# DLRM on one core: the last five tiles gathered by 64 samples, with two of their four dot rounds made a phase earlier

**Profile.** The page is one execution under the profiler, slowest core; times in us unless marked ns, Lnnn a source line. Parts: engine busy times, 40 slices in busy tenths (PEclk is TensorE's granted clock), DMA queues, the critical chain, the costliest instruction groups (busy, mean ns, idle before and its releaser), DMA issues.

```text
span 553.0 us, 10621 instructions
## 1 busy us (share of the span) xinstructions
PE 519.1 (94%) x3216; PEld 442.6 (80%) x3216; DVE 271.0 (49%) x588; ACT 229.3 (41%) x505; POOL 387.6 (70%) x414
## 2 busy tenths in 40 slices
PE   3999789999999999999999989999998999989997
PEld 2788669898989888787888878798887879788886
DVE  7888765354444444353434435344443535344342
ACT  4477545353433524252533424352432425334242
POOL 6777777777777777777777777777777777777100
PEclk9999899999999999999999999999999999989999
DMA  7675743333333333333333333333333333333100
GB/s 160 168 203 132 212 86 55 54 56 55 56 53 57 55 53 56 55 56 54 56 54 55 55 56 56 53 56 55 55 54 57 54 55 55 56 53 53 21 0 2
DMA packets 21192, 37.18 MB, mean 67 GB/s; under 512 B 10912, under 2 KB 12320, under 8 KB 21136
## 3 DMA queue, kind: packets, MB, share of 16 engines
q0 software_dynamic: 13024, 26.70, 30.3%
q1 hardware_dynamic: 7872, 9.61, 6.0%
q10 hardware_dynamic: 240, 0.20, 0.1%
HBM read 36.46 MB, written 0.01 MB: 66 GB/s over the span
## 4 chain that ended last, share of the span: by engine, by line
PE 48%; POOL 31%; issue 12%; DVE 3%; ACT 3%; DMA 3%; DVEq 0%; ACTq 0%
POOL ring L413 31%; PE banks L879 14%; PE banks L823 12%; PE banks L739 6%; PE banks L859 5%; PE turned L757 4%; PE banks L832 3%; DMA ring<-tables,rows 2%; PE banks L841 1%; PE banks L889 1%; PE turned L859 1%; PE banks L798 1%; ACT z_rows L509 1%; ACT z L512 1%; ACT w_top L438 1%
## 5 line engine op out<-in xcount | busy, mean ns | idle before, releaser
L413 POOL DMA_INDIRECT ring<-tables,rows x407 | 386.4, 949 | 126.2 <-issue 120.2
L879 PE MATMUL banks<-w_top,z 128*128 128x512 f32 x744 | 191.5, 403 | 3.0 <-ACT z L512 1.0
L879 PEld LDWEIGHTS banks<-w_top,z 128*128 128x128 f32 x744 | 134.8, 190 | 31.8 <-ACT z L512 5.7
L823 PEld LDWEIGHTS banks<-vecs 128*123 128x123 f32 x1024 | 114.4, 188 | 2.9 <-ACT vecs L444 1.3
L823 PE MATMUL banks<-vecs 128*123 128x104 f32 x1024 | 115.3, 271 | 1.1 <-ACT vecs L444 1.1
L686 DVE COPY dots<-banks 32x208 f32<-32x208 f32 (+1 forms) x128 | 67.7, 529 | 71.7 <-PE banks L823 70.5
L444 ACT ACTIVATE vecs<-turned 128x512 f32<-128x512 f32 (+1 forms) x56 | 56.8, 1014 | 110.5 <-PE turned L757 110.3
L493 ACT ACTIVATE dots<-banks 32x208 f32<-32x208 f32 x128 | 67.9, 530 | 72.5 <-PE banks L823 71.7
L604 DVE COPY vecs<-turned 128x512 f32<-128x512 f32 (+1 forms) x56 | 55.9, 998 | 51.1 <-PE turned L757 50.8
L757 PE MATMUL turned<-ident,ring 128*128 128x128 f32 x407 | 62.9, 275 | 13.3 <-DMA ring<-tables,rows 10.1
L757 PEld LDWEIGHTS turned<-ident,ring 128*128 128x128 f32 x407 | 48.7, 142 | 24.4 <-issue 18.6
(11 more groups left out here) (81 smaller groups left out, 359.7 us busy)
## 6 DMA issues: line engine op xcount, KB each, us to landing
spare<-tables SPq DMA_DIRECT2D x1152, 0.5 KB
ring<-tables,rows POOLq DMA_INDIRECT x407, 3.3
staged<-top_w SPq DMA_DIRECT2D x12, 512.0 KB, 4.0
staged<-bot_w SPq DMA_DIRECT2D x1, 512.0 KB
b_rows<-top_b SPq DMA_DIRECT2D x1, 512.0 KB
w_rows<-top_w SPq DMA_DIRECT2D x1, 512.0 KB
staged<-dense SPq DMA_DIRECT2D x6, 64.0 KB, 2.3
staged<-dense SPq DMA_DIRECT2D x3, 128.0 KB, 4.0
```

Source lines behind the costliest of these rows:

```text
L413: nc.gpsimd.indirect_dma_start(out=ring[:, f, :], out_offset=None, in_=table_rows, in_offset=bass.IndirectOffsetOnAxis(ap=rows[:, k, f:f + ...
L823: last = nc.tensor.matmul(dot_banks[n][0:DOT_ROWS, g // 4, g % 4 * P:g % 4 * P + 4 * TABLES], group.rearrange("p q f -> p (q f)")[:, 0:DOT ...
L879: last = nc.tensor.matmul(C[:, c, :], z0[:, zs, k, :], w_top1[:, k, ws, outputs(c)], start=at == 0, stop=at == len(products) - 1)
```

**Starting point.**

- profiled execution: 554.61 us, span 553.0 us
- TensorE busy (matmuls): 519.1 us, 94%
- VectorE, ScalarE busy: 271.0 us, 229.3 us
- GpSimd busy: 387.6 us, of it 407 gathers 386.4 us, 949 ns each
- idle of GpSimd before gathers: 126.2 us, of it "issue" 120.2 us
- a gather from issue to landing: 3.3 us
- dots, 1024 matmuls 128x104: 115.3 us, 271 ns each
- vecs copies (ScalarE, VectorE): 1014 ns, 998 ns, both shapes of a unit together
- mean granted TensorE clock: 0.992

**Computes.**

```python
x = relu(dense_x @ bot_w0.T + bot_b0)          # 13 -> 512
x = relu(x @ bot_w1.T + bot_b1)                # 512 -> 256
x = relu(x @ bot_w2.T + bot_b2)                # 256 -> 128
ly = vmap(lambda W, idx: W[idx])(emb_W, lS_i)  # 26 rows of 128 for each sample
T = concatenate([x[:, None, :], transpose(ly, (1, 0, 2))], axis=1)
Z = einsum('bid,bjd->bij', T, T)               # 27 x 27 dots
R = concatenate([x, Z[:, _LI, _LJ]], axis=1)   # 128 + 351
z = relu(R @ top_w0.T + top_b0)                # 479 -> 1024
z = relu(z @ top_w1.T + top_b1)                # 1024 -> 1024
p = sigmoid(z @ top_w2.T + top_b2)
```

**Patch.** For tiles 11 to 15 a gather brings two tables' rows for 64 samples in place of one table's rows for 128. Three units of four such gathers (24 tables, first 64 samples) come first, then one unit with the last two tables for all 128 samples, then three units for the other 64 samples. Their row numbers are rearranged once, by a VectorE copy and 16 small transfers early in the run. Dot rounds 0 and 1 of such a tile are made in the phase that gathers it, after its fourth unit; rounds 2 and 3 in the next phase. Phase 11 makes six rounds, phases 12 to 15 make four, the last stretch makes two. One step of the second top layer moves with them: in phases 12 to 15 it is the last but two of its own phase, as ("part", 5), where most phases before have it at the start of the next one, as ("left", 5); only phase 15 had it so before.

```diff
+
+FIRST_BY_64 = 11
+BY_64 = NT - FIRST_BY_64
+PAIRED = TABLES - 2
+UNITS_BY_64 = [(0, 4), (4, 4), (8, 4), (12, 2), (14, 4), (18, 4), (22, 4)]
+NATURAL = 3
+
...
 
-
-PHASE_15 = PHASE[:-1] + [("part", 5), PHASE[-1]]
-LAST = [("left", 6), ("dot", 0), ("dot", 1), ("dot", 2), ("dot", 3), ("left", 7), ("pairs", 0), ("pairs", 1),
+PHASE_64 = [
+    ("left", 6), ("dot", 2), ("dot", 3), ("left", 7), ("pairs", 0), ("pairs", 1), ("turn", 0), ("flat",), ("x part",),
+    ("turn", 1), ("flat part", 0), ("flat part", 1), ("x in vecs",), ("z turn", 0), ("turn", 2), ("z turn", 1),
+    ("part", 0), ("part", 1), ("turn", 3), ("part", 2), ("next dot", 0), ("x",), ("turn", 4), ("part", 3), ("part", 4),
+    ("next dot", 1), ("part", 5), ("turn", 5), ("turn", 6)]
+DOTS_AT = {("part", 2): ("next dot", 0), ("part", 4): ("next dot", 1)}
+
+
+def phase_of(k):
+
+    if k < FIRST_BY_64:
+        return PHASE
+    if k == FIRST_BY_64:
+        return sum(([s] + ([DOTS_AT[s]] if s in DOTS_AT else []) for s in PHASE), [])
+    return ([("left", 5)] if k == FIRST_BY_64 + 1 else []) + PHASE_64
+
+
+
+
+LAST = [("left", 6), ("dot", 2), ("dot", 3), ("left", 7), ("pairs", 0), ("pairs", 1),
         ("x half", 0), ("flat",), ("x half", 1), ("weigh left",), ("flat part", 0), ("flat front", 1), ("z turn", 0),
         ("flat back", 1), ("part", 0), ("z turn", 1), ("part", 1), ("part", 2), ("part", 3)] + [
...
+        self.units = UNITS_BY_64 if self.by_64 else UNITS
         self.nth_by_row = sum(t < number for t in TILES_BY_ROW)
 
...
         return each * self.number + plus
+
+    def has_last_table(self, u):
+        return u == (NATURAL if self.by_64 else NU - 1)
+
+    def gathered(self, u):
+
+        return sum(t.units[u][1] - (t.by_row and t.has_last_table(u)) for t in map(Tile, range(self.number + 1)))
+
+    def kept(self, units):
+
+        n = NU * self.half + units
+        return NU * self.pair + (n + 1) // 2, NU * self.pair + n // 2
 
     def turned(self, n, plus=0):
...
 
+        def is_paired(tile, u):
+            return tile.by_64 and u != NATURAL
+
         def vecs_out(tile, u):
-            first, count = UNITS[u]
+            if is_paired(tile, u):
+                second, v = divmod(u, NATURAL + 1)
+                at = PITCH * tile.half + PITCH // 2 * second
+                groups = vecs[:, at:at + PITCH // 2, :, 1 + 8 * v:9 + 8 * v]
+                return groups.rearrange("p g q f -> p f q g")
+            first, count = (PAIRED, 2) if tile.by_64 else UNITS[u]
             groups = vecs[:, PITCH * tile.half:PITCH * tile.half + PITCH, :, 1 + first:1 + first + count]
             return groups.rearrange("p g q f -> p f q g")
 
-        def turned_in(n, u):
-            return turned[n % 2][:, 0:UNITS[u][1], :].rearrange("p f (q g) -> p f q g", q=4)
+        def turned_in(tile, n, u):
+            some = turned[n % 2][:, 0:tile.units[u][1], :]
+            if is_paired(tile, u):
+                return some.rearrange("p c (e q g) -> p (c e) q g", e=2, q=4)
+            return some.rearrange("p f (q g) -> p f q g", q=4)
 
...
+                if nth == 0:
+                    sp.wait_ge(by_feature_made, 1)
+                    for second in range(2):
+                        for e in range(2):
+                            for q in range(4):
+                                to, of = 64 * e + 16 * q, 32 * q + 16 * second
+                                sp.dma_start(rows_by_64[to:to + 16, second, :, :], by_feature[of:of + 16, e, :, :])\
+                                  .then_inc(by_64_in, 16)
             sp.wait_ge(probs_made, 1)
...
+            def gather(k, u, slot, row):
+                nc.gpsimd.indirect_dma_start(
+                    out=ring[:, slot, :], out_offset=None, in_=table_rows,
+                    in_offset=bass.IndirectOffsetOnAxis(ap=row.bitcast(U32), axis=0)).then_inc(gathered[u], 16)
+
             def gather_unit(k, u):
...
+                    if not (f == BY_ROW and k in TILES_BY_ROW):
+                        gather(k, u, f, rows[:, k, f:f + 1])
+
+            def gather_by_64(k, u):
+                first, count = UNITS_BY_64[u]
+                second, v = divmod(u, NATURAL + 1)
+                for c in range(count):
+                    if u != NATURAL:
+                        gather(k, u, first + c, rows_by_64[:, second, k - FIRST_BY_64, 4 * v + c:4 * v + c + 1])
+                    elif not (c == 1 and k in TILES_BY_ROW):
+                        gather(k, u, first + c, rows[:, k, PAIRED + c:PAIRED + c + 1])
 
...
+            for k in range(FIRST_BY_64):
                 for u in range(NU):
                     if k == HALVES and u == 0:
                         pool.wait_ge(rows_step, 8)
                     if k > 0:
                         pool.wait_ge(turns, (k - 1) * NU + u + 1)
                     gather_unit(k, u)
+            pool.wait_ge(by_64_in, 16 * 16)
+            for k in range(FIRST_BY_64, NT):
+                for u, (first, count) in enumerate(UNITS_BY_64):
+
+                    held = UNITS if k == FIRST_BY_64 else UNITS_BY_64
+                    last = max(n for n in range(NU) if held[n][0] < first + count)
+                    pool.wait_ge(turns, (k - 1) * NU + last + 1)
+                    gather_by_64(k, u)
 
 
         @block.scalar
...
-                    nc.scalar.activation(vecs_out(k, u), turned_in(n, u), ACT.Copy).then_inc(act_kept, 1)
+                    nc.scalar.activation(vecs_out(k, u), turned_in(k, n, u), ACT.Copy).then_inc(act_kept, 1)
 
...
                         make_rows(HALVES, HALVES * TILES, 4)
+                        nc.vector.tensor_copy(
+                            by_feature[:, :, :, :], rows[:, FIRST_BY_64:NT, 0:PAIRED].rearrange(
+                                "p t (j e) -> p e t j", e=2)).then_inc(by_feature_made, 1)
                         make_list()
                     elif kind == "x":
                         take_x(Tile(0))
...
-                        dve.wait_ge(dots_filled, i.count(4, n[0] + 1))
+                    elif kind in ("dot", "next dot"):
+                        dve.wait_ge(dots_filled, (k if kind == "next dot" else i).count(4, n[0] + 1))
                         for q in (2, 3):
                             last = nc.vector.tensor_copy(dots_out(n[0], q), dots_in(dot_banks[n[0]], q))
                         last.then_inc(dots_dve, 1)
...
                 n = NU * k.half + u
                 if not (k.number == 0 and u < 2):
                     pe.wait_ge(dve_kept if n % 2 else act_kept, k.turned(n))
-                first, count = UNITS[u]
-                by_row = k.by_row and u == NU - 1
-                lacking = k.nth_by_row + k.by_row if u == NU - 1 else 0
-                pe.wait_ge(gathered[u], k.count(16 * count, 16 * (count - lacking)))
+                first, count = k.units[u]
+                by_row = k.by_row and k.has_last_table(u)
+                pe.wait_ge(gathered[u], 16 * k.gathered(u))
                 if by_row:
                     pe.wait_ge(rows_by_sp[k.nth_by_row % PLACES], 16 * P * (k.nth_by_row // PLACES + 1))
                 for c in range(count):
                     row_of = ring[:, first + c, :]
-                    if by_row and first + c == BY_ROW:
+                    if by_row and c == 1:
                         row_of = spare[:, k.nth_by_row % PLACES, :]
                     last = nc.tensor.transpose(turned[n % 2][:, c, :], row_of, ident[:, :])
                 last.then_inc(turns, 1)
...
                         turn(k, n[0])
                     elif kind == "left":
                         top1_part(n[0])
-                    elif kind == "dot":
+                    elif kind in ("dot", "next dot"):
+                        t = k if kind == "next dot" else i
+                        if n[0] == 0 or (n[0] == 2 and t.by_64):
+                            by_act, by_dve = t.kept(NATURAL + 1 if kind == "next dot" else NU)
+                            pe.wait_ge(act_kept, by_act)
+                            pe.wait_ge(dve_kept, by_dve)
                         if n[0] == 0:
-                            pe.wait_ge(act_kept, i.turned(0, NU if i.half else (NU + 1) // 2))
-                            pe.wait_ge(dve_kept, i.turned(0, NU if i.half else NU // 2))
-                            pe.wait_ge(x_kept, i.count(1, 1))
+                            pe.wait_ge(x_kept, t.count(1, 1))
                             if first:
                                 pe.wait_ge(zero_made, 1)
                             else:
-                                pe.wait_ge(zt_high, i.count(2, 0))
-                                pe.wait_ge(zt_low, i.count(2, 0))
+                                pe.wait_ge(zt_high, t.count(2, 0))
+                                pe.wait_ge(zt_low, t.count(2, 0))
                         elif n[0] == 1:
                             if not first:
-                                pe.wait_ge(z_kept, i.count(2, 0))
```

(26 more changed lines are left out.)

**Outcome.** Faster: a run takes 0.83% less time than it did.

The changed kernel takes 549.25 us (median of four, 549.1 to 550.27) beside 554.29 us for the kernel before on the same chip: a ratio of 0.9917, 95% interval 0.99 to 0.9934, that is 3.7 to 5.5 us less; the medians differ by 5.0 us. The profiled execution took 550.27 us with a span of 548.5.

A forecast was written before the change was run, and what follows sets the result against it. GpSimd's gathers were taken to set the pace, with TensorE just behind. Waits of 6.1 us less 2.4 us of new gaps left 3.7 us, under the 5.3 us ceiling; 554.0 - 3.6 = 550.4 us, range 549.0 to 552.7.

The forecast's parts named there:

- Who pays: TensorE, tiles 11 to 14: the moved dot rounds are paid from its waits for gathered rows, up to about 6 us.
- The ceiling: Behind the last gather: at most about 5.3 us to win, 3.5 us of dot rounds plus 1.8 us of TensorE lateness.
- the 1.8 us: Last turn of tile 15: starts at 518.86 us though rows are there at about 517.0; gained if TensorE were on time.
- The term that was too large: New gaps before the pairs and the flatten, with fewer steps between: 0.6 us a phase over four phases, 2.4 us.
- The 0.25 us: Last tile: places before the pairs and the flatten already show about 0.25 us each, even with more work between.
- The other side: New order costs TensorE 1.7 us or more a phase, 7 us over four; end at about 555 us; chance of slower 0.07.

**Why the prediction was right, and which term was too large.**

**The main cause.** The kernel is 5.0 us faster (3.7 to 5.5), most of it because two dot rounds of the last tile, 32 matmuls of 3.5 us, no longer stand behind the last gather. With these rounds put back behind it, and all else of the change kept, the kernel took 552.6 us instead of 549.25: 3.4 us of the gain (3.7 if each kernel is compared with the kernel before of its own set). They are free where they are now, since TensorE still waits 0.84 us for the last gather. The other 1.3 us (0.8 to 2.1) come with the gathers by 64 and the new order of steps, which no run separates, and in part with the clock.

**Who pays.** The prediction held that TensorE's waits for gathered rows in tiles 11 to 14, about 6 us, pay for the moved work, which itself stays. They were 6.33 us, and 1.35 us of them were left after, beside the new wait of 0.84 us at tile 15. With only tile 15 gathered by 64, so that the rounds went into a phase without waits, the kernel took 553.79 us beside 553.88: no gain, and the last turn came 4 us after its rows. With tiles 13 to 15, whose phases 13 and 14 held 3.05 us of waits, it took 549.89 us.

**The ceiling.** The prediction put it at 5.3 us: 3.5 us of dots and 1.8 us by which TensorE was late at the last turn in the profile. The size nearly held, since 1.3 us of the gain are there without the early rounds, with the last turn on time. But the 1.8 us were not what they were taken for, a lack of time in the phases. About 1.4 to 1.6 us of them were one fall of the granted clock to half, at 486 us, which two waits of 1.14 and 0.62 us had preceded. With the two rounds left out of the kernel before, and the clock full there, the last turn (517.42 us) still came about 0.8 us after its rows (last gather at 513.33 us and 3.3 us to landing), because six matmuls of the second top layer, 1.5 us, stand between the last two turns. In the changed kernel they stand ahead of both.

The mean clock differs between executions. Of 16 runs of the kernel before, the eight whose mean clock was 0.989 to 0.993 took 554.0 to 554.9 us, and the eight at 0.994 to 0.998 took 552.9 to 553.7. The four at 0.997 and 0.998 have their middle at 553.4 us, and the seven runs with the rounds put back, all at 0.997, at 552.6: so 0.8 us of the 1.3 are there at equal clock. The changed kernel took 549.1 to 549.4 us in three runs at 0.997, with their middle at 549.14, so at an undisturbed clock the gain is about 4.3 us. That the rest of the 5.0 us comes from fewer falls of the clock is likely and not shown: the seven runs at 0.997 still spread over 1.3 us. The fourth run of the changed kernel, 550.27 us at 0.993, is no evidence for it either. It is the profiled one, its clock fell at 264 us with waits behind it, and its last gather began 0.7 to 1.3 us later than in the other profiles.

By the Trainium skill, "TensorE: Matmul & The Clock Gate", Part 1, the clock has two levels, 2.4 GHz and 1.2 GHz, and idleness of TensorE brings the lower one. The trace agrees as far as it goes: the granted clock went from 1.00 to 0.50, right behind two waits. Most such pairs of waits in these traces were followed by full clock, so what decides is open.

**The term that was too large.** The prediction took off 2.4 us for new gaps, 0.6 us in each of four phases, because fewer steps stand between the last dot round and the pairs, and before the flatten. From the last turn unit of tile 13 to that of tile 14 the kernel before took 485.96 - 453.95 = 32.01 us with 1.76 us of waits, so 30.25 us; the changed one took 486.29 - 454.99 = 31.30 us with 0.85, so 30.45 us. The new gap is 0.2 us a phase, not 0.6. The 0.25 us that the prediction took from the last tile is idle time of the weight loads (PEld), not of the matmuls. Such a place stands ahead of the pairs before and after, 0.24 and 0.23 us long, and costs nothing there: the six matmuls ahead of it start 1.47 us before the first of the pairs (462.81 to 464.28 us in the kernel before), as six do that have no such place behind them (454.12 to 455.59). With 0.8 us in place of 2.4 the waits no longer limit, and the sum goes to its ceiling of 5.3 us and 548.7 us. The forecast of 550.4 us was therefore 1.15 us too high, inside its range of 549.0 to 552.7.

**The other side.** New gaps of 1.7 us a phase, which would have made the kernel slower, did not show.

**What stays open.** Leaving out the two rounds alone gave 4.4 us (two runs at a clock of 0.998, 549.3 us, beside 553.4 for the kernel before at 0.997 and 0.998: 4.1), while the tail in the traces shrinks by 3.4. The clock falls account for some of the difference; the remaining 0.7 us are not settled. The gathers by 64 landed in 2.9 us instead of 3.3; no run separates that from the new order of steps. It does not reach the time unless TensorE is on time, and then is worth at most 0.4 us.

**What to carry to other kernels.**

When one engine feeds another without a stop, work of the second that stands behind the last delivery is paid in full, and the same work ahead of it is free as long as the second engine still waits there: sum its waits over the phases before the last one, and spread the moved work over as many phases as the sum asks for. Moving it within the last phase alone gained nothing here, since that phase had no waits. Before a delay in one profile is counted as something to win, look at the granted clock of that stretch.

**What the runs showed of the hardware.**

- The granted clock of TensorE fell to 0.50 after two short waits close together: 1.14 and 0.62 us at 484 to 486 us in the kernel before; 1.34 and 0.38 us at 420 to 422 us with only tile 15 by 64; 0.95 and 0.91 us at 262 to 264 us in the changed kernel, in a tile gathered as before; 1.16 and 0.61 us at 325 to 327 us with the two rounds left out. A single wait of 1.73 us, at 388 to 390 us with the two rounds put back, was followed by full clock. Most pairs were too: in the kernel before 1.21 and 0.62 us at 325 to 327 us, and 1.20 and 0.75 us at 420 to 422 us. From 64 us to the last matmul no trace shows a fall without such a pair ahead of it. The fall in the kernel before cost 1.4 to 1.6 us. The other falls have waits of TensorE for rows behind them, which can absorb what they cost.
- All seven runs with the rounds put back, and all four with tiles 13 to 15 by 64, kept a mean clock of 0.997, and so did three of four of the changed kernel, while 12 of 16 runs before and 8 of 10 with only tile 15 by 64 were below that. In tiles gathered by 64 the last unit has four gathers instead of one or two, and so one wait at the end of a phase where there were two. That this is why the clock holds is likely from these counts and was not tested by itself.
- An indirect gather of two tables' rows for 64 samples costs GpSimd the same as one table's for 128 (946 and 944 ns), and landed sooner, 2.9 us and 3.3.
